# Choice of experts: the first two low parts of weights are made by VectorE at the head of the next stage, and two constants are cast first

## The chip, the cores and the metric

The kernel runs on one NeuronCore of a Trainium2 chip. The metric is the device time of one execution in microseconds (us); a median over executions is given with the lowest and the highest.

## The reference

One transformer layer in float32 on x of 2 x 1024 tokens, 512 wide. Causal attention with 16 heads of 32, added to x, then a layer norm; then a mixture of experts, added, and a second layer norm. The part that matters here:

```
scores = sqrt(softplus(flat @ router_w.T))          # 2048 tokens x 32 experts
_, idx = top_k(scores + expert_bias, 4)
topv = take(scores, idx) / (sum of the four + 1e-20)
for each expert e:                                  # gate_w, up_w: 256 x 512, down_w: 512 x 256
    out += p[:, e] * (silu(clip(x @ wg.T, -7, 7)) * clip(x @ wu.T, -7, 7)) @ wd.T
out += the same with the shared expert's weights, for all tokens
```

## The kernel before

The program is a row of blocks; at the end of a block all engines meet in a barrier. `project` makes q, k and v, `attend` the attention, `mix` the output projection, the first layer norm and the router's logits. Then come the blocks around the change: `route` (the choice of experts), `experts`, and `combine` (gather the four results of each token, weigh and add them, second layer norm).

Matrix products of float32 values are made as three products of two parts (`split3`): a high part, which ScalarE copies out in the type float32r, and a low part, the value less its high part, which is made by a subtraction. For the weights of the experts ScalarE makes the high part (`w_hi`) and Pool (GpSimd) the low part (`w_lo`). An expert's weights are 3072 columns on 128 partitions. Expert 0 is the shared expert, 1 to 32 the others. Raw weights have three buffers (`w_raw`, RAW = 3), high and low parts four each (WB = 4).

`route`. SP loads the bias, stores the activations `x1_all` to the array `xs` (rows for the shared expert), loads the raw weights of experts 0 to 2, and reads back the first two tiles `xt`. Pool makes four constants (L913 to L917: `iota_i`, `tile_i`, `ones`, `before`), then the low parts of experts 0 and 1 (L919 to L923), each when ScalarE has its high part (L933 to L935). VectorE runs the choice as one chain in which each instruction waits for the one before (L959 to L1086): softplus by way of ScalarE's Exp and Ln, a square root, the bias (L1000), the eight largest of each row (L1004), their indices (L1008), their cast to float (`idx_f`, L1011), the cast of the row 0..31 (`iota_f`, L1014), the comparison of the two (`hot`, L1016), the counts and ranks by PE, `slots` (L1062: the row in `xs` to which each of a token's four copies goes), the cast of `tile_i` (L1066), and the table of which tile belongs to which expert.

`experts`. A tile is 128 rows of `xs`. Tiles 0 to 15 are all tokens, for the shared expert. From tile 16 on come the tokens sorted by expert, each expert's number rounded up to full tiles; 96 tiles in all are computed. The engines' orders are written out by hand:

- Pool (L1148 to L1186): a memset of `zeros`, the loads of the raw weights of experts 3 and 4, then for each of 16 tiles and each of 4 choices one indirect DMA (L1173) that scatters the 128 rows of `x1_all` to `xs` by `slots`, 64 in all; then zeros to the unused tiles of `ys`; then, for the experts from 2 on, the low part (L1162) and the load of the expert three further on (L1157).
- SP (L1188 to L1229): loads `xt` two tiles ahead (L1196) and stores `y` (L1203). Ahead of the pair of tiles 16 and 17 it waits for all 64 scatters (`sent`).
- ScalarE: per tile the silu, the high part of x turned (L1243) and of h turned (L1255), the copy of y (L1261); once per expert the high part of weights (L1238), that of expert 2 after tile 7, that of expert 3 after tile 15.
- VectorE: per tile the low part of x turned (L1309, `x_part`), the clip (L1315) and the product with the silu (L1319) (`gated_product`), the low part of h turned (L1325).
- PE: per tile `gate_up` (12 products), the transposes of a later x tile (`turn_x`, L1353) and of h (`turn_h`), and `down` (6 products). `gate_up` of expert q waits for `w_low` to reach q + 1; Pool raises it by 2 at the start (`sem_inc`), for the two low parts that `route` has made.

`combine`. Pool gathers (L1463, 64 indirect DMAs, the mirror of the scatters), VectorE first forms the shares (L1483: `picked`), then sums (L1503, L1509) and norms.

Of the kernel before, what the change touches and what calls it, by code (L numbers as in the profile page):

```python
# [23 lines left out]
ALU = mybir.AluOpType  # L24
# [72 lines left out]
def f32(ap):  # L97

    return ap.bitcast(F32)
# [747 lines left out]
def route(nc, ident, x1_all, logits, bias, xs_shared, slots, score, hot, tile_expert, ends, weights, bufs):  # L847
# [5 lines left out]
    with ExitStack() as ctx:  # L853
        m = Mem(nc, ctx)
# [5 lines left out]
        iota_i = m.sb("iota_i", [P, E], I32)  # L860
        iota_f = m.sb("iota_f", [P, E])
        tile_i = m.sb("tile_i", [P, 1], I32)
        tile_f = m.sb("tile_f", [P, 1])
# [19 lines left out]
        consts = m.sem("consts2")  # L883
        w_in = [m.sem(f"w_first{r}") for r in range(RAW)]
        x_in = [m.sem(f"x_first{r}") for r in range(2)]
        w_high, w_low = m.sem("w_first_high"), m.sem("w_first_low")
        w_at = [slice(q * WCOLS, (q + 1) * WCOLS) for q in range(RAW)]
        did = m.sem("did")
        acted = m.sem("acted")
# [21 lines left out]
        @block.gpsimd  # L911
        def _(pool):
            pool.iota(iota_i[:], [[1, E]], base=0, channel_multiplier=0).then_inc(consts, 1)  # L913
            pool.iota(tile_i[:], [[1, 1]], base=0, channel_multiplier=1).then_inc(consts, 1)
            pool.memset(ones[:], 1.0).then_inc(consts, 1)
            pool.wait_ge(consts, 3)
            pool.affine_select(out=before[:], in_=ones[:], compare_op=ALU.is_gt, fill=0.0, base=0,  # L917
                               pattern=[[1, P]], channel_multiplier=-1).then_inc(consts, 1)
            for q in range(2):  # L919
                pool.wait_ge(w_high, q + 1)  # L920
                pool.tensor_tensor(bufs.w_lo[:, w_at[q]], bufs.w_raw[q][:], f32(bufs.w_hi[:, w_at[q]]),
                                   ALU.subtract).then_inc(w_low, 1)
            pool.wait_ge(w_low, 2)  # L923

        @block.scalar
        def _(act):
# [27 lines left out]
        def _(dve):  # L954
# [4 lines left out]
            dve.scalar_tensor_tensor(u[0][:], logits[:], -1.0, logits[:], ALU.mult, ALU.min).then_inc(did, 1)  # L959
            dve.wait_ge(did, steps())  # L960
            dve.sem_inc(magnitude, 1)
            dve.wait_ge(acted, 1)
            dve.tensor_scalar(u[2][:], u[1][:], 1.0, None, ALU.add).then_inc(did, 1)
            dve.wait_ge(did, steps())
# [45 lines left out]
            dve.wait_ge(did, n)  # L1010
            dve.tensor_copy(idx_f[:], idx[:, :, 0:TOPK]).then_inc(did, 1)  # L1011
            dve.wait_ge(did, steps())
            dve.wait_ge(consts, 4)
            dve.tensor_copy(iota_f[:], iota_i[:]).then_inc(did, 1)  # L1014
            dve.wait_ge(did, steps())
            dve.tensor_tensor(hot[:], iota_f[:].rearrange("p (o q e) -> p o q e", o=1, q=1).to_broadcast([P, NT, TOPK, E]),  # L1016
                              idx_f[:].rearrange("p t (k o) -> p t k o", o=1).to_broadcast([P, NT, TOPK, E]), ALU.is_equal).then_inc(did, 1)
            dve.wait_ge(did, steps())
# [44 lines left out]
            dve.wait_ge(did, steps())  # L1063


            dve.tensor_copy(tile_f[:], tile_i[:]).then_inc(did, 1)  # L1066
            dve.wait_ge(did, steps())
            dve.tensor_scalar(under[:], starts[:, 0:E], tile_f[:, 0:1], None, ALU.is_le).then_inc(did, 1)
            dve.wait_ge(did, steps())
            dve.tensor_reduce(tile_q[:], under[:], AX.X, ALU.add).then_inc(did, 1)  # L1070
# [20 lines left out]
RAW = 3  # L1091
# [12 lines left out]
def experts(nc, weights, bufs, x1_all, slots, xs, ys, ident, tile_expert, ends):  # L1104


    with ExitStack() as ctx:
# [16 lines left out]
        w_in = [m.sem(f"expert_w_in{r}") for r in range(RAW)]  # L1124
        w_high = m.sem("expert_w_high")
        w_low = m.sem("expert_w_low")
        sent = m.sem("sent")
        zeroed, rest_out = m.sem("zeroed_e"), m.sem("rest_out")
        x_in = [m.sem(f"xt_in{p}") for p in range(2)]
# [17 lines left out]
        def last_pair(eng):  # L1147
            return eng.value_load(ends[0:1, E + 1:E + 2], min_val=(NT + E) // 2 - 1, max_val=TILES_MAX // 2 - 1)  # L1148
# [5 lines left out]
        @block.gpsimd  # L1154
        def _(pool):
            def load(q):
                pool.dma_start(w_raw[q % RAW][:], weights[:, q * WCOLS:(q + 1) * WCOLS]).then_inc(w_in[q % RAW], 16)  # L1157

            def low(q):

                pool.wait_ge(w_high, q + 1)
                pool.tensor_tensor(w_lo[:, slot[q]], w_raw[q % RAW][:], f32(w_hi[:, slot[q]]), ALU.subtract).then_inc(w_low, 1)  # L1162
                if q + RAW < NQ:
                    pool.wait_ge(w_low, q + 1)
                    load(q + RAW)

            pool.memset(zeros[:], 0.0).then_inc(zeroed, 1)
            pool.sem_inc(w_low, 2)
            for q in range(2):
                load(q + RAW)  # L1170
            for t in range(NT):
                for k in range(TOPK):
                    pool.indirect_dma_start(xs, bass.IndirectOffsetOnAxis(ap=slots[:, t, k:k + 1], axis=0),  # L1173
                                            x1_all[:, t, :], None).then_inc(sent, 16)

            last = last_pair(pool)
            unused = pool.value_load(ends[0:1, E + 2:E + 3], min_val=1, max_val=TILES_MAX // 2 + 1)
            pool.wait_ge(zeroed, 1)
            with pool.Fori(last + 1, TILES_MAX // 2 + 1) as j:
                pool.dma_start(ys[bass.ds(j * 2 * P, 2 * P), :].rearrange("(t p) d -> p t d", p=P),  # L1180
                               zeros[:]).then_inc(rest_out, 16)
            for q in range(2, NQ):
                low(q)
            stored = value(pool, unused * 16)
            pool.wait_ge(zeroed, 1)
            pool.wait_ge(rest_out, stored)  # L1186
# [112 lines left out]
        @block.vector  # L1299
        def _(dve):  # L1300
            dve.sem_inc(x_low, 2)
            dve.sem_inc(clipped, 2)
            dve.sem_inc(h_done, 2)
            dve.sem_inc(h_low, 2)

            def x_part(n, p):
                dve.wait_ge(x_high, n + 1)
                at = slice(p * D, (p + 1) * D)
                dve.tensor_tensor(xT_lo[:, at], ps_x[:, at], f32(xT_hi[:, at]), ALU.subtract).then_inc(x_low, 1)  # L1309

            def gated_product(n, p):
                dve.wait_ge(gu_done, n + 3)
                dve.wait_ge(h_done, n + 1)
                both = slice(p * 2 * I, (p + 1) * 2 * I)
                dve.tensor_scalar(gu[:, both], ps_gu[:, both], ALPHA, -ALPHA, ALU.min, ALU.max).then_inc(clipped, 1)  # L1315
                dve.wait_ge(gated, n + 1)
                dve.wait_ge(hT_done, n + 1)
                at = slice(p * I, (p + 1) * I)
                dve.tensor_tensor(h[:, at], ps_gu[:, 2 * p * I:(2 * p + 1) * I], gu[:, (2 * p + 1) * I:(2 * p + 2) * I],  # L1319
                                  ALU.mult).then_inc(h_done, 1)  # L1320

            def h_part(n, p):
                dve.wait_ge(h_high, n + 1)
                at = slice(p * I, (p + 1) * I)
                dve.tensor_tensor(hT_lo[:, at], ps_h[:, p * D:p * D + I], f32(hT_hi[:, at]), ALU.subtract).then_inc(h_low, 1)  # L1325

            x_part(0, 0)
            x_part(1, 1)
            gated_product(0, 0)
            x_part(2, 0)  # L1330
            last = last_pair(dve)
            with dve.Fori(0, last) as j:
                for n, p in ((2 * j + 1, 1), (2 * j + 2, 0)):
                    gated_product(n, p)
                    x_part(n + 2, p)
                    h_part(2 * j + (1 - p), 1 - p)
            gated_product(2 * last + 1, 1)
            x_part(2 * last + 3, 1)
            h_part(2 * last, 0)
            h_part(2 * last + 1, 1)  # L1340

        @block.tensor
        def _(pe):
# [3 lines left out]
            def turn_x(n, p, j):  # L1347

                pe.wait_ge(x_in[p], 16 * j + 16)
                pe.wait_ge(x_low, n + 1)  # L1350
                for c in range(DC):
                    at = slice(p * D + c * P, p * D + (c + 1) * P)
                    tr = pe.transpose(ps_x[:, at], xt[:, at], ident[:])  # L1353
                tr.then_inc(xT_done, 1)
# [6 lines left out]
            def gate_up(n, p, q):  # L1361
                pe.wait_ge(w_low, q + 1)
                pe.wait_ge(x_low, n + 3)
                pe.wait_ge(h_done, n + 1)
                pairs = []
                for c in range(DC):
                    pairs += parts(xT_hi, xT_lo, slice(p * D + c * P, p * D + (c + 1) * P),
                                   (q % WB) * WCOLS + c * 2 * I, 2 * I)
                product(pe, ps_gu[:, p * 2 * I:(p + 1) * 2 * I], pairs).then_inc(gu_done, 1)

            def turn_h(n, p):
                pe.wait_ge(h_done, n + 3)
                pe.wait_ge(h_low, n + 1)
                for c in range(IC):
                    tr = pe.transpose(ps_h[:, p * D + c * P:p * D + (c + 1) * P],
                                      h[:, p * I + c * P:p * I + (c + 1) * P], ident[:])
                tr.then_inc(hT_done, 1)
# [14 lines left out]

            turn_x(0, 0, 0)
            turn_x(1, 1, 0)
            gate_up(0, 0, 0)
            turn_x(2, 0, 1)
            gate_up(1, 1, 0)
            turn_x(3, 1, 1)
            turn_h(0, 0)
            last = last_pair(pe)  # L1400
            with pe.Fori(0, last) as j:
                q = experts_of(j, 4)
# [181 lines left out]
```

## Time and profile before

| what | us |
|---|---|
| median of 3 executions (lowest, highest) | 1269.33 (1268.83, 1272.3) |
| the execution profiled: its own time | 1272.81 |
| the execution profiled: span of its trace | 1271.2 |
| busy PE, VectorE, ScalarE, Pool | 1033.7, 642.8, 500.3, 534.8 |
| idle of PE before a transpose of x, for `xt` (one wait) | 13.9 |

In the rows, L12 is line 12 of the kernel. PE is the matrix engine, PEld its weight loads, DVE is VectorE, ACT ScalarE, POOL GpSimd, SP SyncE; a q behind an engine's name is its sequencer, which issues DMAs. Times count from the start of the span. An entry of the timeline is: start, duration (for a row with "x2" from the first's start to the last's end), engine, line, operation, out<-in with partitions x columns and type, and in square brackets how long the engine sat idle before it and what released it. [...]

### The profile page before, as it was taken

How to read it: one execution, taken by the hardware profiler on the slowest of the kernel's cores; microseconds unless marked ns; L12 is line 12 of the kernel's file. 1: busy time of each engine (PE TensorE's matmuls, PEld its weight loads, DVE VectorE, ACT ScalarE, POOL GpSimd, SP SyncE). 2: the span in 40 equal slices, each digit the busy share in tenths (PEclk: the TensorE clock that was granted, in tenths of full speed). 3: DMA queues.
4: the chain of work that ended last, by engine and by line, in shares of the span. 5: the costliest groups of instructions: out<-in, count | busy, mean ns of one | idle time of the engine just before them, and what ended most of it. 6: DMA issues, size and time to landing. Idle time of an engine off the chain costs nothing. (4 is left out here: it accounts for less than half of the span.)

```text
span 1271.2 us, 19742 instructions
## 1 busy us (share of the span) xinstructions
PE 1033.7 (81%) x5066; PEld 748.0 (59%) x5067; DVE 642.8 (51%) x1261; ACT 500.3 (39%) x934; POOL 534.8 (42%) x453
## 2 busy tenths in 40 slices
PE   6999779999999999899128959999999999996000
PEld 5777545555555555487117848877778778885000
DVE  3333375666656665077683414344444444444687
ACT  2121005454445454522302415556555555452111
POOL 4000103324333422441147784566575584432774
PEclk9999859999999998999558979999999999999555
DMA  8333472666656664440719876676675677433786
GB/s 316 117 115 116 149 182 77 170 165 169 171 155 170 180 175 128 114 150 1 277 35 375 311 304 221 210 262 249 244 255 206 241 262 256 157 111 113 232 297 221
DMA packets 105765, 243.36 MB, mean 191 GB/s; under 512 B 23792, under 2 KB 24048, under 8 KB 101488
## 3 DMA queue, kind: packets, MB, share of 16 engines
q1 hardware_dynamic: 89856, 157.29, 39.4%
q0 software_dynamic: 15856, 85.47, 19.1%
q8 instruction: 21, 0.34, 0.1%
q14 instruction: 32, 0.26, 0.1%
HBM read 140.59 MB, written 97.65 MB: 187 GB/s over the span
## 5 line engine op out<-in xcount | busy, mean ns | idle before, releaser
L1162 POOL TENSOR_TENSOR expert_w_lo<-w_raw,expert_w_hi 128x3072 fp32r<-128x3072 f32 x31 | 211.4, 6818 | 158.6 <-ACT expert_w_hi L1238 158.5
L566 DVE TENSOR_REDUCE mx<-ps_s 128x1 f32<-128x512 f32 (+3 forms) x384 | 197.2, 552 | 117.4 <-PE ps_s L589 90.1
L523 ACT ACTIVATE probs<-ps_st 128x512 f32<-128x512 f32 (+1 forms) x320 | 156.6, 551 | 178.8 <-PE ps_st L609 178.7
L464 POOL TENSOR_SCALAR_AFFINE_SELECT probs<-probs 128x256 f32<-128x256 f32 x128 | 51.0, 406 | 259.6 <-ACT probs L523 258.0
L105 PE MATMUL ps_gu<-expert_w_hi,xT_hi 128*128 (+1 forms) x384 | 153.1, 399 | 6.2 <-POOL expert_w_lo L1162 2.2
L589 PE MATMUL ps_s<-ks,qs 96*128 96x512 f32 (+3 forms) x384 | 143.4, 398 | 16.2 <-DVE mx L558 15.1
L1315 DVE TENSOR_SCALAR gu<-ps_gu 128x512 f32<-128x512 f32 x96 | 66.4, 691 | 175.8 <-PE ps_gu L105 175.8
L105 PE MATMUL ps_gu<-expert_w_hi,xT_lo 128*128 (+1 forms) x384 | 151.5, 395 | 0.0
L105 PE MATMUL ps_gu<-expert_w_lo,xT_hi 128*128 (+1 forms) x384 | 150.7, 392 | 0.0
L630 PE MATMUL ps_o<-probs,vs 128*64 128x512 f32 (+3 forms) x768 | 148.2, 508 | 0.0
L609 PE MATMUL ps_st<-qs,ks 97*128 97x512 f32 (+3 forms) x384 | 137.6, 396 | 1.3 <-ACT probs L523 1.3
L1249 ACT ACTIVATE ps_gu<-gu (+1 forms) x96 | 37.2, 387 | 200.6 <-DVE gu L1315 200.6
L589 PEld LDWEIGHTS ps_s<-ks,qs 96*128 96x128 f32 x384 | 79.4, 208 | 30.9 <-DVE mx L558 15.5
L1238 ACT ACTIVATE expert_w_hi<-w_raw 128x3072 fp32r<-128x3072 f32 x31 | 85.8, 2768 | 22.8 <-PE ps_e L105 22.8
L609 PEld LDWEIGHTS ps_st<-qs,ks 97*128 97x128 f32 x384 | 71.4, 198 | 36.7 <-issue 30.4
L1319 DVE TENSOR_TENSOR h<-ps_gu,gu 128x256 f32<-128x256 f32 x96 | 40.8, 425 | 101.8 <-ACT ps_gu L1249 101.8
L105 PE MATMUL ps_e<-expert_w_hi,hT_hi 128*128 x192 | 84.4, 439 | 5.2 <-DVE hT_lo L1325 4.9
L105 PEld LDWEIGHTS ps_gu<-expert_w_hi,xT_hi 128*128 128x128 f32 x384 | 73.2, 191 | 24.4 <-issue 9.3
L1463 POOL DMA_INDIRECT yr<-ys,slots x64 | 67.0, 1047 | 42.7 <-PEq L1416 23.5
L105 PEld LDWEIGHTS ps_gu<-expert_w_hi,xT_lo 128*128 128x128 f32 x384 | 72.8, 190 | 16.5
L105 PEld LDWEIGHTS ps_gu<-expert_w_lo,xT_hi 128*128 128x128 f32 x384 | 73.2, 191 | 15.8
L630 PEld LDWEIGHTS ps_o<-probs,vs 128*64 128x64 f32 x768 | 47.6, 138 | 50.1 <-issue 39.0
(189 smaller groups left out, 1869.4 us busy)
## 6 DMA issues: line engine op xcount, KB each, us to landing
w_raw<-in_weights_dram POOLq DMA_DIRECT2D x30, 1536.0 KB, 7.0
xs<-zeros SPq DMA_DIRECT2D x32, 784.0 KB
xt<-xs SPq DMA_DIRECT2D x98, 256.0 KB, 2.8
ys<-y SPq DMA_DIRECT2D x96, 256.0 KB, 2.2
qs<-q_hi SPq DMA_DIRECT2D x64, 128.0 KB, 3.2
ks<-k_hi SPq DMA_DIRECT2D x64, 128.0 KB, 3.5
w_raw<-in_weights_dram SPq DMA_DIRECT2D x3, 1536.0 KB, 16.8
ys<-zeros_e POOLq DMA_DIRECT2D x9, 512.0 KB, 7.4
```

Source lines behind the costliest of these rows:

```text
L105: mm = pe.matmul(out, l, r, start=(first and n == 0), stop=(last and n == len(pairs) - 1))
L464: pool.affine_select(out=at, in_=at, compare_op=ALU.is_ge, fill=0.0, base=0, pattern=[[0, 2], [1, P]], channel_multiplier=-1).then_inc(mas ...
L523: act.activation(probs[x][k % 3][:, lo:lo + n], ps_st[u % 3][:, 0:n], ACT.Exp).then_inc(exp_done, 1)
L566: dve.tensor_reduce(out, ps_s[n % 3][:, 0:w], AX.X, ALU.max).then_inc(s_taken, 1)
L589: mm = pe.matmul(bank[:, 0:w], qs[i % RING][0:3 * HD, t * P:(t + 1) * P], ks[i % RING][0:3 * HD, k0:k0 + w], start=True, stop=not diag, sk ...
L609: mm = pe.matmul(ps_st[u % 3][:, at:at + w], ks[i % RING][:, kb * P:(kb + 1) * P], qs[i % RING][:, q0:q0 + w], start=True, stop=True)
L630: mm = pe.matmul(ps_o[g][x * W:(x + 1) * W, q0:q0 + w], vs[m % 2][:, kb, x, :], probs[x][k % 3][:, col:col + w], start=(kb == 0), stop=(k ...
L1162: pool.tensor_tensor(w_lo[:, slot[q]], w_raw[q % RAW][:], f32(w_hi[:, slot[q]]), ALU.subtract).then_inc(w_low, 1)
L1238: act.activation(w_hi[:, slot[q]], w_raw[q % RAW][:], ACT.Copy).then_inc(w_high, 1)
L1315: dve.tensor_scalar(gu[:, both], ps_gu[:, both], ALPHA, -ALPHA, ALU.min, ALU.max).then_inc(clipped, 1)
L1319: dve.tensor_tensor(h[:, at], ps_gu[:, 2 * p * I:(2 * p + 1) * I], gu[:, (2 * p + 1) * I:(2 * p + 2) * I], ALU.mult).then_inc(h_done, 1)
L1463: pool.indirect_dma_start(yr[p][:, k, :], None, ys_rows, bass.IndirectOffsetOnAxis(ap=slots[:, t, k:k + 1], axis=0)).then_inc(gathered[p], 16)
```

## The change

Pool's two subtractions in `route` are taken out. VectorE makes the same two low parts at the head of `experts`: the first before its first `x_part`, the second after `x_part(2)`. A semaphore `w_first_low` counts them; PE waits for the first ahead of its first `gate_up` and for the second ahead of its loop. Pool's loads of the weights of experts 3 and 4, which overwrite the raw weights of experts 0 and 1, move behind the scatters of tiles 0 and 2 (4 and 12 scatters) and each waits for `w_first_low`. In `route`, VectorE casts `iota_f` and `tile_f` right after its first instruction instead of where they are used.

```diff
@@ route
-        w_high, w_low = m.sem("w_first_high"), m.sem("w_first_low")
+        w_high = m.sem("w_first_high")
@@ route, Pool
-            for q in range(2):
-                pool.wait_ge(w_high, q + 1)
-                pool.tensor_tensor(bufs.w_lo[:, w_at[q]], bufs.w_raw[q][:], f32(bufs.w_hi[:, w_at[q]]),
-                                   ALU.subtract).then_inc(w_low, 1)
-            pool.wait_ge(w_low, 2)
@@ route, VectorE
             dve.sem_inc(magnitude, 1)
+            dve.wait_ge(consts, 4)
+            dve.tensor_copy(iota_f[:], iota_i[:]).then_inc(did, 1)
+            dve.wait_ge(did, steps())
+            dve.tensor_copy(tile_f[:], tile_i[:]).then_inc(did, 1)
+            dve.wait_ge(did, steps())
             dve.wait_ge(acted, 1)
...
-            dve.wait_ge(consts, 4)
-            dve.tensor_copy(iota_f[:], iota_i[:]).then_inc(did, 1)
-            dve.wait_ge(did, steps())
...
-            dve.tensor_copy(tile_f[:], tile_i[:]).then_inc(did, 1)
-            dve.wait_ge(did, steps())
@@ experts
+        w_first_low = m.sem("w_first_low")
@@ experts, Pool
             pool.sem_inc(w_low, 2)
-            for q in range(2):
-                load(q + RAW)
             for t in range(NT):
+                if t in (1, 3):
+                    q = t // 2
+                    pool.wait_ge(w_first_low, q + 1)
+                    load(q + RAW)
                 for k in range(TOPK):
@@ experts, VectorE
+            def first_low(q):
+
+                dve.tensor_tensor(w_lo[:, slot[q]], w_raw[q][:], f32(w_hi[:, slot[q]]), ALU.subtract).then_inc(w_first_low, 1)
+
+            first_low(0)
             x_part(0, 0)
             x_part(1, 1)
             gated_product(0, 0)
             x_part(2, 0)
+            first_low(1)
             last = last_pair(dve)
@@ experts, PE
             turn_x(1, 1, 0)
+            pe.wait_ge(w_first_low, 1)
             gate_up(0, 0, 0)
             turn_x(2, 0, 1)
             gate_up(1, 1, 0)
             turn_x(3, 1, 1)
             turn_h(0, 0)
+            pe.wait_ge(w_first_low, 2)
             last = last_pair(pe)
```

## Rows read from the trace of the kernel before

**Rows 1.** Stages: length, PE, PEld, DVE, ACT, POOL busy, granted clock, DMA share, GB/s

```profile
612.00:664.00 52.00, 4.75 (x34) 2.56 (x34) 45.28 (x103) 11.02 (x8) 14.43 (x6) 0.54 0.47 182
664.00:747.00 83.00, 73.20 (x342) 59.85 (x342) 29.55 (x54) 25.44 (x52) 63.49 (x68) 0.93 0.86 313
...
756.00:1168.00 412.00, 399.43 (x1970) 328.00 (x1969) 174.23 (x327) 220.62 (x360) 224.57 (x59) 1.00 0.62 218
```

**Rows 2.** Timeline of the choice of experts: Pool's subtractions and VectorE's casts

```profile
632.27 13.27 POOL L921 TENSOR_TENSOR expert_w_lo<-w_raw,expert_w_hi 128x3072 fp32r<-128x3072 f32 x2 [19.63 <-ACT expert_w_hi L935]
632.37 6.62 DVE L1011 CAST idx_f<-idx 128x64 f32<-128x64 uint32 x1
639.02 6.56 DVE L1014 CAST iota_f<-iota_i 128x32 f32<-128x32 int32 x1
645.61 2.29 DVE L1016 TENSOR_TENSOR hot<-iota_f,idx_f 128x2048 f32<-128x2048 f32 x1
```

**Rows 3.** Timeline of VectorE: a sum of 512 columns, and casts while Pool is idle

```profile
647.94 0.69 DVE L1019 TENSOR_TENSOR route_u<-hot 128x512 f32<-128x512 f32 x1
...
659.80 0.20 DVE L1062 CAST slots<-value_k 128x64 uint32<-128x64 f32 x1
660.03 0.15 DVE L1066 CAST tile_f<-tile_i 128x1 f32<-128x1 int32 x1
```

**Rows 4.** Timeline around the barrier: the head of the experts' stage

```profile
662.75 0.14 DVE L1086 TENSOR_SCALAR ends<-ends 1x1 int32<-1x1 int32 x1
663.40 0.95 POOL L1167 MEMSET zeros_e<- 128x1024 f32 x1 [17.87 <-POOLq L853]
664.20 1.94 PE L1353 MATMUL ps_x<-ident,xt 128*128 128x128 f32 x8 [2.82 <-SPq L1192]
664.30 1.33 POOL L1157 DMA_DIRECT2D w_raw<-in_weights_dram  x2
665.93 1.05 POOL L1173 DMA_INDIRECT xs<-x_all,slots  x1 [0.30 <-issue]
...
674.48 1.04 PE L1353 MATMUL ps_x<-ident,xt 128*128 128x128 f32 x4 [2.68 <-DMA xt<-xs]
```

**Rows 5.** All scatters, by line: shortest/median/longest ns; first and last start

```profile
L1173 POOL DMA_INDIRECT xs<-x_all,slots x64: 956/960/1049, 665.9 to 745.7; - x64
```

**Rows 6.** Timeline around tile 16, the first that needs the scatters

```profile
749.98 0.34 SPq L1196 DMA_DIRECT2D xt<-xs  x1
755.79 1.12 PE L1353 MATMUL ps_x<-ident,xt 128*128 128x128 f32 x4 [13.88 <-DMA xt<-xs]
...
765.42 2.76 ACT L1238 ACTIVATE expert_w_hi<-w_raw 128x3072 fp32r<-128x3072 f32 x1
```

**Rows 7.** Timeline of the head of the choice of experts

```profile
611.80 0.69 DVE L959 SCALAR_TENSOR_TENSOR route_u<-logits 128x512 f32<-128x512 f32 x1 [7.11 <-PEq L661]
612.24 0.40 POOL L917 TENSOR_SCALAR_AFFINE_SELECT before<-ones_r 128x128 bf16<-128x128 bf16 x1
613.05 0.63 ACT L928 ACTIVATE route_u<-route_u 128x512 f32<-128x512 f32 x1
```

**Rows 8.** ScalarE's second high part (timeline), and busy time by stage as in rows 1

```profile
633.13 2.76 ACT L935 ACTIVATE expert_w_hi<-w_raw 128x3072 fp32r<-128x3072 f32 x1 [0.94 <-DMA w_raw<-in_weights_dram]
...
646.00:664.00 18.00, 4.75 (x34) 2.56 (x34) 14.13 (x35) 0.00 (x0) 0.60 (x1) 0.59 0.00 1
```

**Rows 9.** Timeline of the combine stage: gathers on Pool beside VectorE's instructions

```profile
1170.34 2.29 DVE L1483 TENSOR_TENSOR picked<-hot,score 128x2048 f32<-128x2048 f32 x1
1171.01 2.50 POOL L1463 DMA_INDIRECT yr<-ys,slots  x1 [23.54 <-PEq L1416]
...
1190.47 0.95 POOL L1463 DMA_INDIRECT yr<-ys,slots  x1 [0.30 <-issue]
...
1202.39 1.29 DVE L1503 TENSOR_TENSOR z<-x_all,yh 128x512 f32<-128x512 f32 x2
1202.66 1.24 POOL L1463 DMA_INDIRECT yr<-ys,slots  x1 [0.30 <-issue]
```

## Prediction

> **What bounds the kernel now.** I read the busy times by stage first [rows 1]. The choice of experts is 612 to 664 us, the first sixteen tiles of the experts' stage 664 to 747, and the other tiles 756 to 1168, with a gap between. In the last stage PE is busy 399 of 412 us at a granted clock of 1.00, so it takes as long as PE's work does and simply starts when it is let start. In the choice of experts VectorE is busy 45 of 52 us and nothing else is near it: this stage is one chain on VectorE.
>
> The timeline of the choice of experts [rows 2] shows where VectorE's 45 us go: the cast of `idx_f` (64 columns) takes 6.62 us and the next, of `iota_f` (32 columns), 6.56 us. Pool's two subtractions L921 take 13.27 us together, 6.64 each, and start at 632.27, 0.10 us before the first cast; each cast ends about where one of them ends (632.27 + 6.64 = 638.91 against 638.99, then 645.54 against 645.58). Casts while Pool is idle, one of as many columns and one of a single column, take 0.20 and 0.15 us [rows 3]. So the casts don't compute for 13 us, they are kept out until Pool is done.
>
> The experts' stage opens with the rows 4. Pool issues two weight loads, and then 64 scatters one after the other, 0.96 us each with 0.30 us between them [rows 5]: (0.96 + 0.30) x 64 = 80.9 us, from 665.93 to 746.6. PE meanwhile works through tiles 0 to 15, is done at about 741.9, and then stands 13.88 us until tile 16 has come, a load that SP issues only when all scatters have landed (749.98; the tile's transposes begin at 755.79) [rows 6]. Hence the path to the end is: VectorE through the choice of experts, the barrier, **Pool's 64 scatters**, tile 16, PE. What happens on PE or VectorE at the head of the experts' stage has 13.88 us of cover; what happens on Pool there has none.
>
> **The change part by part.**
> (a) Pool's two subtractions leave the choice of experts. `idx_f` should cost what the cast of `slots`, with as many columns, costs, 0.20 us: 6.62 - 0.20 = 6.42 us saved. `iota_f` leaves the chain, with its gap of 0.03: 6.59 us. `tile_f` too: 0.15 + 0.04 = 0.19 us. Sum 13.20 us.
> (b) Both constants' casts now stand between L959 (ends 612.49) and the wait for ScalarE's Exp (ends 613.68) [rows 7]. Pool's fourth constant is ready at 612.64. 612.64 + 0.20 + 0.15 and two gaps of 0.03 make 613.05, 0.6 us before Exp ends: cost nothing. Without that cover they would cost 0.4 us.
> (c) Does something else then end the stage? VectorE would end at 662.89 - 13.20 = 649.7. ScalarE's second high part ends at 635.89, and the DMA share is 0.00 after 646 [rows 8], so the loads of this block have landed before. No: the whole 13.20 us goes through the barrier.
> (d) `first_low`, twice, on VectorE: 128x3072, two inputs in SBUF. `hot` (2048 columns, 2.29 us) and L1019 (512 columns, 0.69) give (2.29 - 0.69) / 1536 = 1.04 ns a column, so 2.29 + 1024 x 1.04 ns = 3.36 us each [rows 2, 3]. In time since the barrier I keep the clock of the old trace. The first starts between Pool's memset (663.40) and PE's first transpose (664.20), taken at 663.8, and ends at 667.2. x_part(0) follows, so the first gate product starts at about 668.0 and not 666.74. In return PE's wait of 2.68 us for `xt` [rows 4] should go, since no weight load is now ahead of that load. The second `first_low` follows x_part(2), at about 675.2, and ends at 678.6; PE enters its loop near 680, where it did at 681. Even with both, 6.7 us, wholly on PE's path they would lie inside the 13.88 us. Cost nothing; without the cover, up to 6.7.
> (e) Pool's queue. The two loads (1.33 us together) move behind the scatters 4 and 12. The same instructions are issued in all, so the last scatter moves by nothing. Pool now waits twice. The first wait stands after scatter 4 (664.65 + 4 x 1.26 = 669.7, against 667.2), the second after scatter 12 (about 680.8, against 678.6); the holds of (f) only make Pool later. No stall. The loads feed ScalarE's high(3), at 765.42 [rows 6]: some 80 us ahead. Cost nothing.
> (f) **What VectorE's subtractions do to Pool's scatters.** In the stage of before nothing of the sort overlaps: the 64 scatters take 956 to 1049 ns [rows 5]. The combine stage has the same kind of instruction beside VectorE's work [rows 9]. A gather takes 0.95 us while VectorE rests (1190.47). The one that started at 1171.01, inside `picked` (2.29 us, two SBUF inputs, ends 1172.63), took 2.50 and ended at 1173.51: 0.88 us behind the end of `picked`. The one at 1202.66, inside the first of two z sums (0.69 us each, the first 1202.39 to 1203.08), ended at 1203.90, 0.82 us behind it. So an indirect DMA that begins inside such an instruction starts over at its end. The first `first_low` covers the start of scatter 1 (664.65): held until 667.2, with the start of (d) anywhere from 663.40 to 664.20 a loss of 2.1 to 2.9 us, 2.5 taken. The second falls across the stream: scatters begin every 1.26 us, so the loss lies between 3.36 - 1.26 = 2.1 and 3.36 us, 2.7 taken. Together 5.2 us, bounds 4.2 to 6.3, all on the path. If held scatters did not count, nothing: that end is a rival below.
> [...]
>
> **The sum.** -13.2 + 5.2 = -8.0 us. The execution profiled took 1272.81 us (span 1271.2), so it would take 1264.8; it was itself 3.5 us above the median of the runs. From the median, 1269.33 - 8.0 = **1261.3 us**.
>
> **Rivals.**
> 1. The scatters are not held (the 2.50 us would be the first gather of a block, and the others chance). Nothing is given back: 1269.33 - 13.2 = 1256.1. Against it: the two ends that sit 0.82 and 0.88 us behind a VectorE end.
> 2. Pool stalls at its new wait. The second `first_low` sits behind x_part(2), and this behind `xt` of tile 2, whose load now competes with scatters. With the first hold alone Pool arrives at 680.8 + 2.5 = 683.3 on the old clock; every us by which the `first_low` ends later is lost, in place of the second hold of 2.7. If `xt` came at 674.48 as before, it would end near 680.6 and cost nothing more. To end at 689.7 (`xt` some 9 us later than before) costs 6.4 us and gives 1265.0; 693.7 gives 1269, no change. Against it: the weight loads, the largest transfers ahead of `xt`, have moved away.
> 3. The other side: the casts are slow by themselves (a conversion from integers that takes some 6.6 us) and not kept out by Pool. Then `idx_f` saves nothing, and `iota_f`, which would begin at 612.7, would run until 619.3 where Exp ends at 613.68: of its 6.6 us only 1.0 is hidden. Saved are 1.0 + 0.2 = 1.2 us, and the held scatters still cost 5.2: +4.0 us, 1273.3. It decides from the point where the two casts keep more than 8.0 of the 13.0 us that they lose by the forecast. The short casts of [rows 3], one of them from an integer, and the ends of the long ones at the ends of Pool's work [rows 2] speak against it.
> 4. The change does what it says and the time doesn't move, since tile 16 waits for something other than scatters: then the 13.2 us would turn up as a longer wait. The stage is closed by a barrier and all later work follows it, so I see no room for that.
>
> **Chances.** Forecast (net -6.9 to -9.0 us) 0.76; rival 1, 0.11; rival 2, 0.06; rival 3, 0.04; rival 4 and what I don't see, 0.03. A difference of 0.3%, 3.8 us, is about what a measurement of this kernel can tell from none. Forecast, rival 1 and a third of rival 2 are faster by more: 0.89. Same 0.06, slower 0.05. The forecast's own bounds are 1260.3 to 1262.4; the runs of before spread over 3.5 us. The range goes down to rival 1 with a little spread, 1255.5, and up over the near part of rival 2, 1265.0.
>
> **What would show it.** Right: in the choice of experts `idx_f` at 0.2 us, `iota_f` and `tile_f` before the Exp's end, VectorE's last instruction of the stage about 13 us earlier; then two subtractions L13xx of 3.36 us, exactly two scatters of 3 to 4 us in place of 0.96, the other 62 at 0.96; PE's wait ahead of tile 16 grown from 13.9 to some 20 us; everything from there on shifted by 8 us and otherwise alike. Wrong: `idx_f` still at several us (rival 3); all 64 scatters at 0.96 (rival 1); an idle gap on Pool ended by `w_first_low` (rival 2); a stage of tiles 16 and later that is longer than 412 us, which would be a cost that I haven't named.

## The result and the profile after

Five executions of the changed kernel took 1261.49 to 1264.85 us, median 1264.47, against 1268.83 to 1272.63, median 1270.4, for the kernel before. The ratio of the runs on record is 0.9937, 95% interval 0.9918 to 0.9956: 8.0 us faster, between 5.6 and 10.4. The two medians alone lie 5.9 us apart, so the size rests on the traces more than on these few executions: the execution profiled took 1264.69 us, span 1263.0, which is 8.2 us less span than before. The median lies within the forecast's range, but 2.1 us above the narrower 1260.3 to 1262.4 that the sum gave; 1.1 us of that is the kernel before, whose median is now 1270.4 where the forecast started from 1269.33.

The choice of experts after, in the timeline (start, duration, engine and line; in brackets the idle time ahead and its releaser), answers to [rows 2, 3, 7]:

```profile
612.69 0.18 DVE L958 CAST iota_f<-iota_i 128x32 f32<-128x32 int32 x1 [0.19 <-POOL before L917]
613.03 0.15 DVE L960 CAST tile_f<-tile_i 128x1 f32<-128x1 int32 x1 [0.17 <-DVE iota_f L958]
613.80 0.43 DVE L963 TENSOR_SCALAR route_u<-route_u 128x512 f32<-128x512 f32 x1 [0.62 <-ACT route_u L923]
...
632.45 0.19 DVE L1011 CAST idx_f<-idx 128x64 f32<-128x64 uint32 x1
632.68 2.29 DVE L1013 TENSOR_TENSOR hot<-iota_f,idx_f 128x2048 f32<-128x2048 f32 x1
...
649.69 0.14 DVE L1081 TENSOR_SCALAR ends<-ends 1x1 int32<-1x1 int32 x1
```

Read against [rows 2]: the cast of 6.62 us takes 0.19, the one of 6.56 us takes 0.18, and VectorE still sits idle for 0.62 us waiting for Exp. The last instruction of the chain starts at 649.69 instead of 662.75: 13.06 us.

The head of the experts' stage after, Pool and VectorE, answers to [rows 4, 5]:

```profile
650.34 0.95 POOL L1163 MEMSET zeros_e<- 128x1024 f32 x1 [37.69 <-POOLq L853]
650.75 3.36 DVE L1327 TENSOR_TENSOR expert_w_lo<-w_raw,expert_w_hi 128x3072 fp32r<-128x3072 f32 x1 [0.92 <-PEq L853]
651.47 3.71 POOL L1171 DMA_INDIRECT xs<-x_all,slots  x1 [0.18 <-issue]
655.49 0.97 POOL L1171 DMA_INDIRECT xs<-x_all,slots  x1 [0.30 <-issue]
...
662.47 0.96 POOL L1171 DMA_INDIRECT xs<-x_all,slots  x1 [0.30 <-issue]
662.56 3.35 DVE L1327 TENSOR_TENSOR expert_w_lo<-w_raw,expert_w_hi 128x3072 fp32r<-128x3072 f32 x1
663.73 3.02 POOL L1171 DMA_INDIRECT xs<-x_all,slots  x1 [0.30 <-issue]
...
L1171 POOL DMA_INDIRECT xs<-x_all,slots x64: 956/960/3712, 651.5 to 737.2; - x64
```

Scatters 1 and 8 are held, no other. The first subtraction ends at 654.11 and scatter 1 at 655.18, 1.07 us behind; the second ends at 665.91 and scatter 8 at 666.75, 0.84 behind. Scatter 7 began at 662.47, 0.09 us ahead of the second subtraction, and was not held. The holds cost 3.71 - 1.05 = 2.66 and 3.02 - 0.96 = 2.06 us.

Tile 16 after [rows 6], and the tiles behind it (stage as in [rows 1]):

```profile
741.50 0.34 SPq L1194 DMA_DIRECT2D xt<-xs  x1
748.69 1.11 PE L1357 MATMUL ps_x<-ident,xt 128*128 128x128 f32 x4 [17.13 <-DMA xt<-xs]
...
748.00:1160.00 412.00, 398.82 (x1970) 328.25 (x1970) 174.06 (x327) 220.96 (x360) 223.44 (x59) 1.00 0.61 217
```

PE's busy time behind the gap is what it was (398.8 of 412 us against 399.4). The table cuts both executions at the same events; its rows are differences of starts and ends in the two timelines, and they add up to the difference of the spans.

| part of the path | before | after | difference |
|---|---|---|---|
| start to Pool's first instruction of the choice of experts | 611.78 | 611.80 | 0.0 |
| from there to Pool's memset of `zeros` | 51.62 | 38.54 | -13.1 |
| to the end of scatter 64 | 83.23 | 87.82 | +4.6 |
| to the issue of tile 16's load | 3.35 | 3.34 | 0.0 |
| to VectorE's first instruction of `combine` | 420.36 | 420.48 | +0.1 |
| to the end | 100.86 | 101.02 | +0.2 |
| sum | 1271.2 | 1263.0 | -8.2 |

The row with +0.1 hides two movements. From the issue of tile 16's load to PE it took 5.81 us before and 7.19 after; from there to `combine` 414.55 before and 413.29 after. No run shows what made either of them.

### The profile page after: what moved, and what is told of

Its sections match the earlier page's. It is cut to its first block and busy times, and to the rows that moved or that the text cites. A ratio compares the mean times of both kernels' runs of the same rounds, so it can differ in the third digit from the quotient of the medians.

```text
span 1263.0 us, 19742 instructions
## 1 busy us (share of the span) xinstructions
PE 1032.8 (82%) x5066; PEld 748.2 (59%) x5067; DVE 637.2 (50%) x1263; ACT 500.5 (40%) x934; POOL 526.0 (42%) x451
## 5 line engine op out<-in xcount | busy, mean ns | idle before, releaser
L105 PE MATMUL ps_gu<-expert_w_hi,xT_hi 128*128 (+1 forms) x384 | 153.2, 399 | 10.4 <-DVE xT_lo L1307 7.6
```

Source lines behind the costliest of these rows:

```text
L105: mm = pe.matmul(out, l, r, start=(first and n == 0), stop=(last and n == len(pairs) - 1))
```

## The experiments

The theory: the choice of experts lost 13 us because VectorE's casts (6.62 and 6.56 us, now 0.19 and 0.18) were kept out while Pool subtracted; scatters are the path afterwards; a scatter that begins inside a VectorE instruction with two inputs in SBUF waits for its end (3.71 and 3.02 us above, for 0.96).

**e1: only the casts moved.**

```diff
 dve.sem_inc(magnitude, 1)
+dve.wait_ge(consts, 4)
+dve.tensor_copy(iota_f[:], iota_i[:]).then_inc(did, 1)
+dve.wait_ge(did, steps())
+dve.tensor_copy(tile_f[:], tile_i[:]).then_inc(did, 1)
+dve.wait_ge(did, steps())
...
-dve.tensor_copy(iota_f[:], iota_i[:]).then_inc(did, 1)
...
-dve.tensor_copy(tile_f[:], tile_i[:]).then_inc(did, 1)
```

> The kernel before, with only the casts of iota_f and tile_f moved to the head of the choice of experts; Pool keeps its two subtractions there. My theory (any VectorE instruction of this kind that begins while Pool subtracts is kept out until Pool's instruction ends): idx_f stays at 6.6 us, and then hot, which now comes next and reads two tensors of SBUF, is recorded with some 8.8 us instead of 2.29, held by the second subtraction. VectorE's chain ends only 0.3 us earlier: ratio to before 1.000. Rival one (only casts are kept out, sums of two tensors are not): hot takes 2.29 us, the chain ends 6.8 us earlier, ratio 0.995. Rival two (casts are slow by themselves): iota_f takes 6.6 us at the head, 1.2 us saved, ratio 0.999, and hot 2.29 us.

Ratio 1.0001, interval 0.9987 to 1.0016. Its timeline:

```profile
630.07 13.27 POOL L921 TENSOR_TENSOR expert_w_lo<-w_raw,expert_w_hi 128x3072 fp32r<-128x3072 f32 x2 [19.61 <-ACT expert_w_hi L935]
...
630.26 6.52 DVE L1016 CAST idx_f<-idx 128x64 f32<-128x64 uint32 x1
636.82 8.67 DVE L1018 TENSOR_TENSOR hot<-iota_f,idx_f 128x2048 f32<-128x2048 f32 x1
```

With `iota_f` out of the way `hot` comes next, and takes 8.67 us instead of 2.29: the second subtraction ends at 643.34 and `hot` at 645.49, 2.15 us behind, about its own length. So it isn't casts that are slow, and not casts alone that are kept out. Kept out are both the cast (6.52 us for 0.19) and the comparison of two tensors (8.67 for 2.29). Moving the casts earns next to nothing by itself: the choice of experts is 0.36 us shorter (51.26 for 51.62), and the interval of the ratio allows no more than 1.7 us. With the casts moved, taking Pool's subtractions away earns the other 12.7 of the 13.1 us.

**e2: the two low parts made by Pool at the head of the experts' stage.**

```diff
-pool.sem_inc(w_low, 2)
+for q in range(2):
+    low(q)
 for t in range(NT):
-    if t in (1, 3):
-        q = t // 2
-        pool.wait_ge(w_first_low, q + 1)
-        load(q + RAW)
...
-first_low(0)
...
-first_low(1)
...
-pe.wait_ge(w_first_low, 1)
...
-pe.wait_ge(w_first_low, 2)
```

> The changed kernel, but Pool makes the first two low parts, at the head of the experts' stage ahead of its scatters, and VectorE none. My theory (Pool's scatters are the path to tile 16, and PE's cover of 13.9 us covers nothing on Pool): the choice of experts stays 13.1 us shorter, Pool's last scatter comes 13.3 us later and no scatter is held, so the time is that of the kernel before within 1 us, about 1270, ratio 1.000. Rival (the head of the stage is covered for Pool too): about 1257 to 1260, ratio 0.990 to 0.992.

Ratio 1.0028 (1.0015 to 1.0042), median 1273.9: 3 us above the kernel before (1270.67 in these runs), where 1 us was expected. The cut of the table puts it in its place: the choice of experts takes 38.56 us, so it keeps the 13.1 us, but the scatters' part takes 97.95 instead of 83.23, 14.7 us more, not 13.3. The two subtractions take 6.66 and 6.80 us, waits of 0.3 us stand behind each, and each scatter takes 0.97 us (0.96 before), 0.6 us in 64. Up to the last scatter's end that makes 1.7 us more than in the kernel before. The rest of the 3 us isn't in this trace, whose execution was, with 1269.9 us, the fastest of the ten. PE waited 29.60 us for tile 16. The rival, cover for Pool, is out by more than 10 us: PE's cover is no cover for Pool.

**e3: each subtraction of VectorE in six pieces.**

```diff
-dve.tensor_tensor(w_lo[:, slot[q]], w_raw[q][:], f32(w_hi[:, slot[q]]), ALU.subtract).then_inc(w_first_low, 1)
+for c in range(6):
+    at, col = slice(q * WCOLS + c * D, q * WCOLS + (c + 1) * D), slice(c * D, (c + 1) * D)
+    dve.tensor_tensor(w_lo[:, at], w_raw[q][:, col], f32(w_hi[:, at]), ALU.subtract).then_inc(w_first_low, 1)
```

> The changed kernel with each of the two subtractions of VectorE cut into six of 512 columns. My theory (a scatter that begins inside such an instruction waits for its end): each piece takes 0.69 us, so a scatter is held for at most 0.7 us, all together some 1.0 to 1.8 us in place of 4.8: 3 to 4 us faster than the changed kernel, about 1261, ratio to before 0.990 to 0.991. Rival (the time on VectorE's ports counts, not the length of one instruction; or the first scatter of a block is slow by itself): scatters 1 to 3 and 8 to 11 lose as much in sum, 4.8 us, and the time is that of the changed kernel, 0.9937.

The waits on the semaphore count in sixes. Ratio 0.9913 (0.9895 to 0.9931), median 1259.04. Its head in the timeline:

```profile
647.68 3.70 DVE L1329 TENSOR_TENSOR expert_w_lo<-w_raw,expert_w_hi 128x512 fp32r<-128x512 f32 x6 [0.93 <-PEq L853]
648.40 1.65 POOL L1171 DMA_INDIRECT xs<-x_all,slots  x1 [0.18 <-issue]
650.35 1.28 POOL L1171 DMA_INDIRECT xs<-x_all,slots  x1 [0.30 <-issue]
...
659.41 3.69 DVE L1329 TENSOR_TENSOR expert_w_lo<-w_raw,expert_w_hi 128x512 fp32r<-128x512 f32 x6
660.17 1.35 POOL L1171 DMA_INDIRECT xs<-x_all,slots  x1 [0.30 <-issue]
661.83 1.50 POOL L1171 DMA_INDIRECT xs<-x_all,slots  x1 [0.31 <-issue]
```

VectorE works 0.34 us longer on each part, yet the scatters lose 0.60 + 0.32 + 0.39 + 0.54 = 1.85 us instead of 4.7. What the scatters lose here follows the length of one instruction (0.69 us a piece, 3.36 us whole) and not VectorE's time in sum (3.70 and 3.36 us). The interval of the ratio overlaps that of the change (up to 0.9956, down to 0.9918); the scatters' part (85.05 us against 87.82) shows the 2.8 us on its own.

**e4: a memset in place of each subtraction** (the low parts of the weights of experts 0 and 1 are left out).

```diff
-dve.tensor_tensor(w_lo[:, slot[q]], w_raw[q][:], f32(w_hi[:, slot[q]]), ALU.subtract).then_inc(w_first_low, 1)
+dve.memset(f32(w_lo[:, slot[q]]), 0.0).then_inc(w_first_low, 1)
```

> The changed kernel with a memset to zero in place of each of VectorE's two subtractions: the low parts of the weights of experts 0 and 1 are left out of the products. My theory (two inputs in SBUF hold the scatter): no scatter is held, all 64 at 0.96 to 1.05 us, 4.8 us faster than the changed kernel, about 1259.7, ratio 0.990. Rival (the first scatter after a barrier is slow by itself, or the eighth waits for its transfers behind the weight load): scatter 1 still takes 3 us or more, and the ratio stays at 0.992 to 0.994.

Ratio 0.9903 (0.9875 to 0.9932), median 1258.55. The scatters by line:

```profile
L1171 POOL DMA_INDIRECT xs<-x_all,slots x64: 956/960/1201, 648.7 to 729.9; - x64
```

The longest is 1.20 us and the scatters' part 83.25 us, what it was before the change (83.23). The memset takes 2.62 us of VectorE, twice, and holds nothing that can be seen but 0.15 us of the first scatter. The interval of the ratio overlaps that of the change here too. So the first scatter behind a barrier isn't slow by itself (1.20 us here), and neither is the eighth (0.96 us), whose weight load is issued as in the changed kernel.

**e5: a copy in place of each subtraction** (the low parts of experts 0 and 1 are replaced by their raw weights).

```diff
-dve.tensor_tensor(w_lo[:, slot[q]], w_raw[q][:], f32(w_hi[:, slot[q]]), ALU.subtract).then_inc(w_first_low, 1)
+dve.tensor_copy(w_lo[:, slot[q]], w_raw[q][:]).then_inc(w_first_low, 1)
```

> The changed kernel with a copy of the raw weights in place of each of VectorE's two subtractions (the low parts of experts 0 and 1 are replaced by their raw weights): one input in SBUF, and by the granted rate of the 512-column tensor_scalar (0.43 us) a copy of 3072 columns takes 1.7 us. Theory A (what holds a scatter is any use of the second port, by a second input or by double speed): the scatter that begins inside a copy ends some 0.9 us behind the copy's end, so scatter 1 takes about 1.9 us and one other up to 2.6. Theory B (only a second input holds it, as the memset's run suggests at first sight): scatter 1 takes 1.2 us as with the memset, the others 0.96.

One execution, 1261.68 us. Two scatters are held, as theory A says, and theory B is out. VectorE's two copies, and then Pool's instructions:

```profile
648.48 2.16 DVE L1327 CAST expert_w_lo<-w_raw 128x3072 fp32r<-128x3072 f32 x1 [0.92 <-PEq L853]
659.32 1.75 DVE L1327 CAST expert_w_lo<-w_raw 128x3072 fp32r<-128x3072 f32 x1
...
648.07 0.95 POOL L1163 MEMSET zeros_e<- 128x1024 f32 x1 [37.70 <-POOLq L853]
649.20 2.50 POOL L1171 DMA_INDIRECT xs<-x_all,slots  x1 [0.18 <-issue]
...
658.99 2.21 POOL L1171 DMA_INDIRECT xs<-x_all,slots  x1 [0.30 <-issue]
```

A copy of 3072 columns in 1.75 us is 0.57 ns a column, against 1.09 of the subtraction, so it does run about twice as fast. What the runs show is that such a copy, with one input, holds scatters (2.50 and 2.21 us), and that the memset, at 0.85 ns a column and with none, doesn't (1.20 us at most); that a second port is the reason is the author's guess, which no run shows. Scatter 1 took 2.50 us and not the 1.9 expected, because the first copy took 2.16 us itself; it ended 1.06 us behind it.

Two details go beyond the theory. The first copy, begun while Pool's memset ran, took 0.41 us longer than the second; the subtraction in the same place did not (3.36 against 3.35). The memset is the likely reason; no run took it away from the copy. And the second held scatter began at 658.99, 0.33 us ahead of the copy, and still ended 0.13 us behind the copy's end (661.07): this copy caught a scatter that was under way, where the subtractions only caught those that had not begun. A copy also costs less, being over sooner: 1.45 + 1.25 = 2.7 us held.

**e7: PE's second wait behind its register load.**

```diff
-pe.wait_ge(w_first_low, 2)
 last = last_pair(pe)
+pe.wait_ge(w_first_low, 2)
```

> The changed kernel with PE's wait for the second subtraction behind the load of the register that sets its loop's end, not ahead of it. Theory A (PE's idle 4.8 us at the loop's head is the wait, and behind it 3.0 us of register work that the wait keeps PE's sequencer from doing early): PE enters its loop 1 to 1.5 us earlier counted from the end of the second subtraction (now 3.0 us behind it), PE's wait ahead of tile 16 grows by as much or more, and the stage's end does not move. Theory B (3.0 us is the fetch of code, or another fixed price): no change at the loop's head. Neither expects a change of the total beyond its scatter.

One execution, 1262.65 us. PE's first product of the loop in the two timelines, the changed kernel first:

```profile
668.92 0.79 PE L105 MATMUL ps_gu<-expert_w_hi,xT_hi 128*128 x1 [4.82 <-DVE xT_lo L1307]
```

and with the wait moved:

```profile
665.57 0.79 PE L105 MATMUL ps_gu<-expert_w_hi,xT_hi 128*128 x1 [3.50 <-DVE h L1317]
```

The second subtraction ends at 665.91 in the one and 663.87 in the other, so the product follows after 3.0 and 1.7 us. Moving the wait behind the register load took 1.3 us off the stall. PE's wait ahead of tile 16 grew only from 17.13 to 17.82, less than expected: PE's clock stays low (granted 0.50 from 665 to 669) for the loop's first 12 products where it was 10 (0.63 us each, then 0.39), and that takes back 0.6 us. The scatters' part is 87.82 us in both: no gain, as the cover says. What the other 1.7 us are wasn't separated; that they are the rest of the loop's register work is a guess. The `h` that the second row names as releaser isn't it: in the code this product waits only for the `h` of tile 0, and in e8 it starts at 669.82, ahead of the `h` of tile 1 (670.20).

**e8: the second subtraction three times.**

```diff
-first_low(1)
+for again in range(3):
+    first_low(1)
+    dve.wait_ge(w_first_low, 2 + again)
```

> The changed kernel with its second subtraction made three times in a row. My theory (each such instruction of 3.36 us lets one scatter through and holds the next, and nothing else on VectorE or PE counts): two further scatters of some 3 us, each hold costing about 2.1 us since the next scatter gets in only between two subtractions: scatters end 4.2 to 5 us later than in the changed kernel, ratio to before 0.997 to 0.998. Rival (holds are a matter of the first and eighth scatter, not of VectorE's work; VectorE's 6.9 us are covered by PE's wait): the ratio stays at 0.993 to 0.994.

Ratio 0.9971 (0.9958 to 0.9983). Pool and PE wait for the right count of subtractions. The three in one row, and the scatters held by them:

```profile
657.32 10.13 DVE L1327 TENSOR_TENSOR expert_w_lo<-w_raw,expert_w_hi 128x3072 fp32r<-128x3072 f32 x3
...
657.43 4.07 POOL L1171 DMA_INDIRECT xs<-x_all,slots  x1 [0.30 <-issue]
661.80 3.09 POOL L1171 DMA_INDIRECT xs<-x_all,slots  x1 [0.30 <-issue]
665.20 3.08 POOL L1171 DMA_INDIRECT xs<-x_all,slots  x1 [0.30 <-issue]
```

Three in a row, one per subtraction, and the scatters' part is 93.12 us, 5.3 more than with one. 2.1 us each are the two further holds; the other 1.1 is that the first scatter here began 0.11 us inside the subtraction (3.11 us held) where in the changed kernel it came 1.17 us into it. The kernel loses 0.0034, some 4 us, though PE's wait ahead of tile 16 still is 16.27 us.

**e6: six pieces, and the zeros behind the low part of expert 2.** The cut had shown another stretch on the path: from the issue of tile 16's load to PE 5.8 us before and 7.2 after, where these loads take 2.8 in the median. Nine stores of 512 KB are issued right behind the last scatter.

```diff
+low(2)
 with pool.Fori(last + 1, TILES_MAX // 2 + 1) as j:
     pool.dma_start(ys[bass.ds(j * 2 * P, 2 * P), :].rearrange("(t p) d -> p t d", p=P),
                    zeros[:]).then_inc(rest_out, 16)
-for q in range(2, NQ):
+for q in range(3, NQ):
     low(q)
```

> The version with six pieces (e3), and Pool's stores of zeros to unused tiles stand behind the low part of expert 2, not right behind the last scatter. Theory A (tile 16's load takes 7.1 us from issue to PE, where such loads take 2.8 in the median, because nine stores of 512 KB are ahead of it or beside it): PE starts tile 16 some 3.5 us after the load's issue, about 3.6 us earlier than with e3; ratio to before 0.988 to 0.989. Theory B (the load is slow because of the last scatters, or the zeros cost as much a little later): within 1 us of e3, ratio 0.991.

Ratio 0.9868 (0.9847 to 0.9890), median 1254.37: 4.7 us below e3 and 10 us below the changed kernel, with an interval clear of both. The load and PE:

```profile
734.00 0.35 SPq L1195 DMA_DIRECT2D xt<-xs  x1
...
736.63 1.12 PE L1360 MATMUL ps_x<-ident,xt 128*128 128x128 f32 x4 [8.11 <-DMA xt<-xs]
```

2.63 us in place of 7.13 with e3, 4.5 us less where 3.6 were expected, and nothing given back behind it (414.2 us to `combine` against 414.5).

**e9: as e6, Pool issues nothing but scatters.**

```diff
-pool.memset(zeros[:], 0.0).then_inc(zeroed, 1)
 for t in range(NT):
-    if t in (1, 3):
-        q = t // 2
-        pool.wait_ge(w_first_low, 6 * q + 6)
-        load(q + RAW)
     for k in range(TOPK):
...
+pool.memset(zeros[:], 0.0).then_inc(zeroed, 1)
 last = last_pair(pool)
@@ SP, first four tiles
     load(n + 2, n % 2)
+    if n % 2 == 1:
+        q = n // 2
+        sp.wait_ge(w_first_low, 6 * q + 6)
+        sp.dma_start(w_raw[q][:], weights[:, (q + RAW) * WCOLS:(q + RAW + 1) * WCOLS]).then_inc(w_sp_in[q], 16)
```

> The version e6, and Pool does nothing else ahead of or between its scatters: the memset of zeros stands behind them, and SP issues the two weight loads. Theory A (every us that leaves Pool's queue ahead of the last scatter leaves the total, as long as PE still waits for tile 16, 8.1 us in e6): memset 0.95 and loads 0.60 + 0.58 leave, so the scatters' part is 2.0 to 2.3 us shorter, and the total with it; ratio to before 0.985 to 0.986 (e6 gave 0.9868). Theory B (the weight loads in SP's queue hold up the loads and stores of tiles 2 to 6, or PE or the barrier sets the time by now): scatters' part shorter by the same, but PE's wait ahead of tile 16 shrinks by more than 3 us or a wait for xt of several us stands in the first tiles, and the ratio stays at 0.987.

ScalarE waits for the weights that SP loads. Ratio 0.9865 (0.9846 to 0.9885), median 1254.13: no difference from e6 that these intervals can tell. From Pool's first instruction of the choice of experts to the last scatter's end it is 121.60 us against 122.80 in e6: 1.2 us, not 2.0 to 2.3. The loads' 1.18 us are gone, but the later scatters are held 0.5 us longer in sum than in e6 (1.20 for 0.71). Of the memset's 0.95 us little is gained: the first scatter starts 0.50 us behind the start of VectorE's first piece where it was 0.72, 0.2 us earlier, and takes 1.27 us for 1.64. What keeps it from starting at once, with no memset ahead of it, no run shows.

## Why the prediction was right

(a) The gain of the choice of experts was forecast at 13.20 us and measured at 13.06 by VectorE's last start, 13.08 by the stage. The missing 0.1 is that VectorE's first instruction behind Exp starts 0.09 us later (613.80 for 613.71), though Exp ends only 0.02 us later. e1 shows that Pool's subtractions carry all of the gain but 0.36 us. (b) and (c) held: `tile_f` ended at 613.18, 0.52 us ahead of Exp's end (0.6 forecast), and VectorE was the last to end. One product was worked out wrong: (0.96 + 0.30) x 64 is 80.6 us and not 80.9; the scatters took 80.7, and no term of the sum uses it.

(d) The subtractions take 3.36 and 3.35 us (3.36 forecast). The first started at 650.75; in time since the barrier that is 663.81 on the old clock, against 663.8. The wait for `xt` of tile 2 went (2.68 us before, no idle time ahead of those transposes at 660.09 after). One smaller step failed: PE was to enter its loop near 667 (680 less 13), 1.4 us behind the end of the second subtraction, and entered at 668.92, 3.0 us behind it. The forecast allowed nothing for where the wait stands: e7 shows that ahead of the register load it costs 1.3 us more than behind it. It also overlooked PE's clock. PE stood idle for 4.82 us at that place and came back at a granted clock of 0.50 of full speed, where before it went on at 1.00 behind 1.23 us. The first stretch of the loop in each kernel, columns as in [rows 1], the kernel before first:

```profile
681.00:684.00 3.00, 2.61 (x12) 2.17 (x12) 1.23 (x3) 0.54 (x2) 2.15 (x3) 1.00 1.03 410
```

and the changed kernel:

```profile
669.00:673.00 4.00, 4.00 (x10) 3.13 (x11) 0.00 (x0) 0.00 (x0) 3.09 (x5) 0.50 0.88 349
```

From its entry into the loop to its last product ahead of tile 16 PE took 62.64 us, 2.1 us more than before (60.52). These two, with tile 16 coming 0.9 us later than forecast, made 17.13 us of the "some 20 us" of PE's wait. The cover took all of it, so the sum is untouched. That was luck of the place: on a path without cover it would have been a term of some 4 us (1.6 of later entry and 2.1).

(e) Pool never waited for `w_first_low` (scatter 5 began at 659.90, long behind the first). (f) 5.2 us were forecast for the holds, with bounds 4.2 and 6.3; 4.7 were measured, 2.66 and 2.06, the latter just under the lower bound of its own range. e3, e4 and e8 turn it three ways (shorter instructions 1.85, a memset 0.15, three 7.4 and 2.7 for the first). Each time the scatters' part follows; the totals follow too, but of the three only e8's interval is clear of the change's. What the prediction called "inside such an instruction" is exact: scatter 7, begun 0.09 us ahead, went free, and the one begun 0.11 us inside (e8) was held. That such a DMA starts over at the instruction's end is what the ends look like: the six scatters held by whole subtractions (two in the changed kernel, four in e8) ended 0.82 to 1.07 us behind the end of one, where a free scatter takes 0.96 from start to end; whether they start over or only go on there, no row tells. One reading of [rows 9] was wrong: the gather at 1190.47 ran beside VectorE's `stats` (1189.92 to 1191.20) and not while VectorE rested; the next, at 1191.72, took 0.95 us as well, and VectorE's idle time of 1.57 us covers it. The size of the second hold was partly luck: had scatter 7 come 0.2 us later, 3.1 us would have been lost, as in e8, and the change would have given 1 us less. Whether a plain DMA of Pool's is held by such a subtraction as well was not tried.

Of the rivals, no hold at all (1256.1) is excluded by the two scatters of 3.71 and 3.02 us, that they are slow for another reason by e4, and slow casts (1273.3) by e1. A stall at the new wait did not occur. The last of them, that tile 16 waits for something besides scatters, wasn't quite idle: the 7 us from its load's issue to PE are the zeros' doing in their larger part (e6), though they did not absorb the gain.

## What to carry to other kernels

A tiny instruction with a duration of microseconds that ends where another engine's instruction ends may be kept out and not slow, as the casts of 6.6 us were here (0.19 and 0.18 without Pool's subtractions); add up such stretches before looking for work to remove. When long two-input work is moved from Pool to VectorE, look at which Pool instructions start in that stretch, and cut the work into pieces if they are on the path (2.8 us here, with six): the holds by a subtraction lasted until the running instruction's end and 0.8 to 1.1 us more. And find what a wait at the end of a chain really includes: here nine stores beside one small load, worth 4.5 us where the change itself gave 8.

## What was not expected of the hardware

A VectorE copy of 3072 columns catches an indirect DMA already begun 0.33 us before (2.21 us, ending 0.13 behind the copy), and one that began during a Pool memset took 2.16 instead of 1.75 us; a subtraction with two inputs does neither (scatter 7 at 0.96 us, 3.36 against 3.35 us), and a VectorE memset of 2.62 us holds nothing but 0.15 us of the first. Behind a wait of 4.82 us PE's granted clock was 0.50 for 10 products, and behind one of 3.50 us in e7 for 12, where the kernel before went on at 1.00 behind 1.23 us. Between executions, the start of the choice of experts lay between 606.4 and 611.8 us with the same code ahead of it, more than half the size of this change; only cuts at equal events, as in the table, make single profiles comparable here.
